# Cross-attention and routed feed-forward: a value-side matrix from 64-row products, values between keys, first normalisation on ScalarE

## The diff under test

Columns of A and rows of B are put in another order: all even heads first, then all odd ones. So a chunk of B comes from 64 rows (even or odd) of the values, and products of an even and an odd chunk alternate on the two halves of the array. The value products and their copies stand between the key products. The first normalisation moves from VectorE to ScalarE (with -mean * rstd from GpSimd), its statistics are spread over the steps, and the loads and the first weight chunks are ordered anew.

```diff
-        vz, o = pview(o, [2, B, HJP], F32)
+        vz, o = pview(o, [3, B, HJP], F32)
...
-        K_BANKS, A_BANKS, V_BANKS, B_BANKS = (0, 1, 6, 7), (2, 3, 4, 5, 0, 1), (3, 4, 5, 6), (3, 4, 5, 6, 3, 4, 5, 6, 0, 1)
+        def head_col(h):
+            return (h % 2 * PAIRS + h // 2) * J
+        def chunk_heads(c, r):
+            base = r * PAIRS * J
+            lo, hi = max(c * P - base, 0), min((c + 1) * P - base, PAIRS * J)
+            return range(lo // J, (hi - 1) // J + 1) if lo < hi else range(0)
+        K_BANKS, A_BANKS, V_BANKS = (4, 5, 6, 7), (0, 1, 2, 3), (4, 5, 6)
+        B_CHUNKS, B_BANKS = (0, 5, 1, 6, 2, 8, 3, 7, 4, 9), (3, 4, 5, 6, 3, 4, 3, 4, 5, 6)
+        S_CUTS = (0, 2, 4, 8, 12, NT)
...
-            sp.dma_start(wv_sb, wv.rearrange("(k p) n -> p k n", p=P)).then_inc(wv_in, 16)
+                    load_wv(0)
+            load_wv(1)
...
+            for c in range(W_PRE - 1):
+                load_w(c)
             load_x_all(2)
...
-                    for b in range(B):
-                        for m in pairs:
-                            mm = pe.matmul(b_bank(c)[:, b], vz[:, m % 2, b, c * P:(c + 1) * P], wo_sb[:, m, :],
+            def b_terms(k, r):
+                return [(k, r, b, m) for b in range(B) for m in chunk_heads(B_CHUNKS[k], r)]
+            def b_product(k, r, b, m, start=False, stop=False):
+                rows, cols = slice(r * DH, (r + 1) * DH), slice(B_CHUNKS[k] * P, (B_CHUNKS[k] + 1) * P)
+                return pe.matmul(b_bank(k)[:, b], vz[rows, m % 3, b, cols], wo_sb[rows, m, :], start=start, stop=stop,
+                                 skip_group_check=True)
+            def make_b(g):
+                at_least(pe, b_lo_ok, (0, 0, 2, 6, 6)[g])
...
+                even, odd = b_terms(2 * g, 0), b_terms(2 * g + 1, 1)
+                rest = b_terms(2 * g, 1)
+                for i in range(len(even)):
+                    end = i == len(even) - 1
+                    mm = b_product(*even[i], start=(i == 0), stop=(end and not rest))
...
+                    mm = b_product(*odd[i], start=(i == 0), stop=end)
...
+                if rest:
+                    pe.wait_ge(half_mm, 1)
+                    for i in range(len(rest)):
+                        mm = b_product(*rest[i], stop=(i == len(rest) - 1))
...
                 if n in (0, 1):
                     scores(n)
-                    if n == 0:
-                        value_side()
                     norm_turn(n + 1)
-                    make_b(*B_CUTS[n:n + 2])
+                    for g in range(3 * n, 3 + 2 * n):
+                        make_b(g)
...
+            for m in range(3):
+                key_side(m)
+            value_side(0)
+            key_side(3)
             pe.wait_ge(con_in, 16)
-            for n in range(A_FIRST, 0):
-                step(n)
-            key_side(A_TURN, PAIRS)
+            norm_turn(0)
+            value_side(1)
+            for m in range(4, PAIRS):
+                key_side(m)
+                value_side(m - 2)
+            for m in (6, 7):
+                value_side(m)
...
+            def normalise(i):
+                at_least(act, x_in[i % 2], (i // 2) * 16)
+                at_least(act, xt_mm, i - 1)
+                act.wait_ge(rstd1, 4 * sum(i >= c for c in S_CUTS[:-1]))
+                src = x_all[:, i] if i < 2 else xbuf[:, i % 2]
+                act.activation(xnb[:, i % 2], src, ACT.Identity, bias=nmr_all[:, i:i + 1],
+                               scale=rstd_all[:, i:i + 1]).then_inc(xn_ok, 1)
...
             def step(n):
+                if n == 0:
+                    w_high(0)
+                    x_high(1)
+                    b_high(0)
+                    w_high(1)
+                    exp(0)
+                    normalise(2)
+                    b_high(1)
+                    b_high(2)
+                    return
+                if n == 1:
+                    w_high(2)
+                    x_high(2)
+                    normalise(3)
+                    w_high(W_PRE - 1)
+                    exp(1)
+                    b_high(3)
+                    b_high(4)
+                    return
...
-                if on(n, 0) and n > 0:
+                if on(n, -2):
+                    normalise(n + 2)
+                if on(n, 0):
                     exp(n)
...
+            act.wait_ge(vz_ok, 1)
+            for m in range(3):
+                key_pair(m)
+            v_even(0)
+            normalise(0)
+            key_pair(3)
+            v_even(1)
+            normalise(1)
+            x_high(0)
+            for m in range(4, PAIRS):
+                key_pair(m)
+                v_even(m - 2)
+            for m in (6, 7):
+                v_even(m)
...
                 if n == 1:
-                    b_low(B_CUTS[1], B_CUTS[1] + 2)
+                    b_low(1)
+                    b_low(2)
+                    dve.wait_ge(xall_in[2], 16)
+                    stats1_of(4, 6)
+                if n == 2:
+                    b_low(4)
...
-                if on(n, -2):
-                    normalise(n + 2)
...
```

More of the change, by code:

```diff
@@ L11 @@
 from contextlib import ExitStack
+import itertools
 import numpy as np
@@ L94, in build @@
         rstd_all = sb("rstd_all", [P, NT], F32)
+        nmr_all = sb("nmr_all", [P, NT], F32)
+        st_all = sb("st_all", [P, 4, 6], F32)
         mhalf = sb("mhalf", [P, NT], F32)
@@ L246, in build @@
         assert max(o, o2) <= ROUTE_END, (o, o2, ROUTE_END)
-        con_in, bc_in, ctx_in, wv_in, mask_in = (sem(n) for n in ("con_in", "bc_in", "ctx_in", "wv_in", "mask_in"))
-        wk_in, wq_in, wo_in, xall_in = sems("wk_in", 2), sems("wq_in", 4), sems("wo_in", 2), sems("xall_in", 3)
+        con_in, bc_in, ctx_in, mask_in = (sem(n) for n in ("con_in", "bc_in", "ctx_in", "mask_in"))
+        wk_in, wq_in, wv_in = sems("wk_in", 2), sems("wq_in", 4), sems("wv_in", 2)
+        wo_in, xall_in, half_mm = sems("wo_in", 2), sems("xall_in", 3), sem("half_mm")
         setup = sem("setup")
@@ L386, in _, with load_w @@
                              wo[g * half:(g + 1) * half].rearrange("(m p) n -> p m n", p=P)).then_inc(wo_in[g], 16)
+            def load_w(c):
+                at_least(sp, w_lo_ok, c - SLOTS + 1)
+                q = w_place(c)
+                sp.dma_start(stage[:, c % SLOTS, :], wt[q // 4, :, q % 4 * QC:(q % 4 + 1) * QC]).then_inc(w_in[c % SLOTS], 16)
+            for c in range(W_PRE - 1):
+                load_w(c)
             load_x_all(2)
@@ L438, in step @@
                     load_w(4 * EARLY + 2)
-            for c in range(W_PRE - 1):
-                load_w(c)
             for n in range(NT + 1):
@@ L497, in head_values @@
                 mm.then_inc(kv_mm, 1)
[L499 to L512, removed]
@@ L514, in value_side, with key_side @@
-            def value_side():
-                pe.wait_ge(wv_in, 16)
-                for m in range(PAIRS):
-                    for r in range(2):
[L518 to L531, removed]
-                    for b in range(B):
-                        for m in pairs:
-                            mm = pe.matmul(b_bank(c)[:, b], vz[:, m % 2, b, c * P:(c + 1) * P], wo_sb[:, m, :],
-                                           start=(b == 0 and m == pairs[0]),
-                                           stop=(b == B - 1 and m == pairs[-1]), skip_group_check=True)
+            def key_side(m):
+                pe.wait_ge(k_ok, PAIRS if m >= 2 else m + 1)
+                pe.wait_ge(wq_in[m // 2], 16)
+                at_least(pe, a_lo_ok, 2 * m - 2)
+                for k in range(KD):
+                    for r in range(2):
+                        rows = slice(r * DH, (r + 1) * DH)
+                        mm = pe.matmul(ps[:, A_BANKS[2 * (m % 2) + r], k * B * J:(k + 1) * B * J],
+                                       wq_sb[rows, m, k * P:(k + 1) * P], kt[rows, m, :], start=(k == 0),
+                                       stop=(k == KD - 1), skip_group_check=True)
+                        if k == KD - 1:
+                            mm.then_inc(a_mm, 1)
@@ new lines, in value_side @@
+            def value_side(m):
+                pe.wait_ge(wv_in[m // (PAIRS // 2)], 16)
+                for r in range(2):
+                    at_least(pe, v_half[r], m - 2)
+                head_values(wv_sb, m, V_BANKS[m % 3])
+            def b_terms(k, r):
[4 more added lines that the diff above has]
+                                 skip_group_check=True)
@@ new lines, in make_b @@
+            def make_b(g):
+                at_least(pe, b_lo_ok, (0, 0, 2, 6, 6)[g])
+                for half in range(2):
+                    pe.wait_ge(wo_in[half], 16)
+                    pe.wait_ge(v_half[half], PAIRS)
+                even, odd = b_terms(2 * g, 0), b_terms(2 * g + 1, 1)
+                rest = b_terms(2 * g, 1)
+                assert len(even) == len(odd)
+                for i in range(len(even)):
+                    end = i == len(even) - 1
```

(123 more changed lines are left out.)

68 lines of the change are left out of this document (27 added, 41 removed).

## The program it belongs to

```python
# x: (2, 1024, 256), context: (2, 77, 256), 16 heads of 64, float32
xn = layernorm(x)
q, k, v = xn @ Wq, ctx @ Wk, ctx @ Wv           # split into 16 heads
attn = softmax(where(mask, -max, q k^T * 64**-0.5))
x = x + (attn @ v) @ Wo + bo
# then: layernorm, top-2 of 9 experts by sigmoid scores, silu(x W1^T) * (x W3^T) @ W2^T, weighted sum
```

## The kernel as it stood

| | |
|---|---|
| median of 3 runs | 441.45 us (439.77 to 442.72) |
| the profiled execution | 439.8 us, span 438.0 us |
| TensorE matmul busy | 408.5 us (93%) |
| VectorE, ScalarE, GpSimd busy | 294.6, 233.4, 253.1 us |
| mean granted TensorE clock | 0.984 |

### One profiled run, no edit

How to read it: one execution, slowest core, us unless ns; L and a number is a source line. 1 busy time by engine, 2 the same in 40 slices (tenths; PEclk the granted TensorE clock), 3 DMA queues, 4 the chain that set the end, 5 groups by cost and what they waited for, 6 DMA issues and landing times.

```text
span 438.0 us, 10047 instructions
## 1 busy us (share of the span) xinstructions
PE 408.5 (93%) x3133; PEld 308.6 (70%) x3133; DVE 294.6 (67%) x719; ACT 233.4 (53%) x407; POOL 253.1 (58%) x187
## 2 busy tenths in 40 slices
PE   8799899999999999677999999999999999999981
PEld 8577577777777787564676777777777777777760
DVE  1868898999999999988879765444444444444320
ACT  3556697888788833406754443444444444444430
POOL 4504799998898974324126554555555555555242
PEclk9999999999999999988999999999999999999996
DMA  8963246766766425117886987999888899888782
GB/s 268 366 245 103 75 133 185 197 192 168 198 186 201 151 70 194 36 49 208 189 153 131 167 140 132 143 139 141 142 140 140 127 144 148 139 138 140 115 103 25
DMA packets 107408, 66.38 MB, mean 152 GB/s; under 512 B 82400, under 2 KB 100704, under 8 KB 107360
## 3 DMA queue, kind: packets, MB, share of 16 engines
q1 hardware_dynamic: 99680, 55.25, 54.1%
q0 software_dynamic: 7680, 10.49, 16.1%
HBM read 36.23 MB, written 9.96 MB: 105 GB/s over the span
## 4 chain that ended last, share of the span: by engine, by line
PE 75%; DVE 13%; DMA 3%; ACT 3%; issue 3%; POOLq 0%; DVEq 0%; POOL 0%; SPq 0%; ACTq 0%
PE ps L744 28%; PE ps L757 14%; PE ps L596 11%; PE ps L573 10%; PE ps L584 3%; PE ps L495 2%; PE ps L568 2%; DMA work<-work 2%; PE ps L534 1%; DVE w_all L1014 1%; DVE work L1059 1%; PE ps L542 1%; DVE work L1068 1%; DMA stage<-in_wt 1%; DMA work<-xn_rows,idx_all 1%
## 5 line engine op out<-in xcount | busy, mean ns | idle before, releaser
L744 PE MATMUL ps<-w_all,work 128*128 x960 | 151.6, 315 | 1.0 <-DVE w_all L1117 0.6
L744 PEld LDWEIGHTS ps<-w_all,work 128*128 128x128 f16 x960 | 94.1, 99 | 48.9 <-issue 1.7
L1546 POOL DMA_INDIRECT out_rows<-work,idx_all x40 | 63.3, 1584 | 94.4 <-ACT work L940 84.5
L1386 DVE SCALAR_TENSOR_TENSOR work<-ps,work 128x352 f32<-128x352 f32 x80 | 41.4, 523 | 67.9 <-PE ps L744 65.9
L757 PE MATMUL ps<-w_all,work 128*128 x680 | 80.8, 273 | 2.6 <-DMA work<-work 2.6
L757 PEld LDWEIGHTS ps<-w_all,work 128*128 128x128 f16 x680 | 66.1, 98 | 13.8 <-issue 3.5
L1525 POOL DMA_INDIRECT work<-xn_rows,idx_all x40 | 54.1, 1351 | 32.7 <-DVE work L1379 11.8
L1473 POOL TENSOR_TENSOR w_all<-stage,w_all 128x1088 f16<-128x1088 f32 x28 | 63.1, 2253 | 13.8 <-ACT w_all L827 13.8
L935 ACT ACTIVATE work<-work 128x704 f16<-128x704 f32 x40 | 31.6, 789 | 61.7 <-DVE work L1386 59.8
L929 ACT ACTIVATE work<-ps 128x352 f32<-128x352 f32 x80 | 36.2, 461 | 43.1 <-PE ps L744 42.6
L573 PE MATMUL ps<-w_all 128*128 128x462 f16 (+1 forms) x288 | 57.4, 336 | 0.0
(11 more groups left out here) (146 smaller groups left out, 542.7 us busy)
## 6 DMA issues: line engine op xcount, KB each, us to landing
stage<-in_wt SPq DMA_DIRECT2D x36, 544.0 KB, 4.4
work<-in_x SPq DMA_DIRECT2D x30, 128.0 KB, 3.7
out_rows<-work SPq DMA_DIRECT2D x18, 128.0 KB, 4.5
xn_rows<-work SPq DMA_DIRECT2D x18, 128.0 KB, 4.2
w_all<-in_x SPq DMA_DIRECT2D x1, 1536.0 KB, 14.2
work<-work SPq DMA_TRANSPOSE x79
w_all<-in_wk SPq DMA_DIRECT2D x2, 512.0 KB, 5.1
w_all<-in_wq SPq DMA_DIRECT2D x4, 256.0 KB, 6.7
```

What stands on the lines that cost most here:

```text
L744: mm = pe.matmul(ps[:, c, 0:half], xt[:, t % 2, block, :], weights(wbase + off, half), start=(k == 0 and n == 0), stop=(k == KD - 1 and n ...
L1386: dve.scalar_tensor_tensor(out=sg[:, t % 2, cols], in0=ps[:, 2 + c, 0:HID // 2], scalar=1.0 / SP_W, in1=sg[:, t % 2, cols], op0=ALU.mult, ...
L1546: pool.indirect_dma_start(out=acc, out_offset=bass.IndirectOffsetOnAxis(ap=idx_all[:, t:t + 1], axis=0), in_=yb[:, t % 2], in_offset=None, ...
```

## Forecast, written ahead of the run

Setup was taken as bound by key-side copies, then the value block, then the value-side matrix; steps by TensorE. About 2.5 us plus 3.6 us, some 6 us, less 1 to 1.5 given back, gave 436.8 us, range 433.4 to 441.0.

## Timing with the edit

New time over old: 0.9952, so close to no change.

The changed kernel takes 439.14 us (median of 20 runs, 437.25 to 441.96) against 440.87 us for the kernel before in the same sessions (20 runs): a ratio of 0.9952, with a 95% interval of 0.9934 to 0.9969. That is 1.7 to 2.1 us less, where 4.6 us were forecast. The profiled execution took 441.96 us, the longest of the twenty, while the profile of before is of an execution near its shortest (439.8 us). So the two spans (440.1 and 438.0 us) can't be compared as they stand; stretches of them can.

The account below looks back on a forecast made before the run.

Parts of the forecast that it names:

- The value products, out of their block and into TensorE's gaps: Setup: the separate 5.3 us value block goes, its copies add about 2.5 to 3 us among key copies; net gain 2.5 us.
- The pairs of 64-row products, which make B: Setup, value-side matrix: a pair costs about one full product, so 52 turns make 11.6 us instead of 15.2, 3.6 us less.
- 1 to 1.5 us given back at the last evictions: Setup's end: evicting the last chunks stands on ScalarE behind two weight conversions and the exponential, costing 1 to 1.5 us.
- The steps neither gain nor lose: Steps of about 9 us after setup: bound by TensorE (9.97 of 10 us), gaining nothing from the lighter VectorE.
- The rival: Steps: ScalarE makes TensorE wait 0.6 us in each of some twelve, ending about 444 us; slower by over 1%, 0.12.
- The experts, taken as unchanged: Expert stage: no term of its own; the change was said to act in the first 60 us.

## Review

### Why the prediction was right in direction and too large

The time, 439.14 us, lies in the range of 433.4 to 441.0, and the kernel became faster as forecast, but by 0.5% instead of 1.05%. The main cause of the gain is the value products, taken out of their block and set between the key products. With them alone put back in a block the kernel took 444.39 us, by the ratios 0.95% of the time more than the changed kernel, and its experts started 2.8 us later. The forecast 4.6 us were not reached since the saving of the half-height products, the largest term, did not show in the time, and since the steps (by some 0.75 us) and the expert stage behind them took longer.

- **The value products, out of their block and into TensorE's gaps: net gain of 2.5 us.** About right. The block's 5.3 us went, tile 0's scores began 3.1 us later (23.31 against 20.22 us), and the value-side matrix B started 2.1 us earlier than before the change (27.28 against 29.39 us). It started 3.3 us earlier than in the changed kernel with the block put back, of which 2.8 us reached the first expert product; but there it also started 1.3 us later than before the change, so not all of that is the block's.
- **The pairs of 64-row products, which make B: 3.6 us less.** This is the step that failed. The mechanism was right: B's 100 half-height instructions take 12.1 us against 15.0 us for 68 of full height, so the pairs run side by side and save TensorE 2.9 us. But the prediction put that saving on the path, and it lies for the most part beside it: about half reached tile 0's probability transposes, and none that the runs resolve reached the end. From 29 us on, ScalarE (9.94 of 10 us busy from 30 to 40 us) and VectorE set the pace with evictions, weight conversions and softmax, and TensorE waits for them. With full-height products put back alone the kernel took 438.72 us, ratio 0.9947 against 0.9952 (the difference is known to some 1.5 us), and its experts started no later.
- **1 to 1.5 us given back at the last evictions.** Seen, in part: TensorE waits 0.9 and 1.1 us at tile 0's probability transposes, but in the kernel before it already waited 0.7 and 0.6 us for VectorE in the same stretch. It is the same limit that took the pairs' worth, so it should have capped the sum instead of being a deduction from it.
- **The statistics, spread over the steps, which the sum gave nothing.** From B's first product to tile 0's transposes the changed kernel took 17.2 us and the kernel before 20.4; with full-height products it still took only 18.7. The 1.6 us left may be VectorE's, which ran the statistics of four tiles there in place of twelve. No run tests it. At these transposes the lead was 5.2 us (44.52 against 49.74 us): that it came near the sum of the prediction is luck, since one term was too large and another left out.
- **ScalarE's normalisation, which the sum gave nothing of its own.** With it put back on VectorE, together with the wait that keeps GpSimd's mask conversion off tile 0's, the kernel took 441.54 us, as long as the kernel before (0.9998) and 2.0 us more than the changed one. Tile 1's still met the conversion and took 2.19 us; in the kernel before it had taken 1.11 us in place of 0.40 for the same reason. The experts started 0.8 us later; where the rest of the 2.0 us went is not settled.
- **The steps neither gain nor lose.** They lost about 0.75 us: GpSimd's two late turns of statistics (1.8 us each) stand ahead of a weight split, and the weight load and ScalarE's conversion behind it come late. Without these turns eight steps took 71.90 us, as before the change (71.85); with them 72.6 to 73.3. The rival, that ScalarE's added normalisation makes TensorE wait 0.6 us in each of twelve steps, did not come: eight steps took 72.5 us with the normalisation on VectorE.
- **The experts, taken as unchanged.** The lead was 3.7 us at the first expert product (197.57 against 201.28 us), close to the 4.6 us forecast, and only about 2 us by the run times. (One profile each; two profiles of the kernel before differ by 2.8 us at this mark.) The stretch between tiles 1 and 5 of the experts took 22.7 us in two profiles of the kernel before and 23.6 to 27.2 us in all eight with the change. In the one pair compared closely the difference was 0.5 us in a weight load, 1.4 us in a transpose and 1.5 us of half clock behind the wait. The 32 tiles behind took the same 175.12 us, and the last two tiles and the last product another 2.1 us more, 1.7 of them at half clock. The profile of the changed kernel was of its slowest execution, so a typical one loses less.

Why the experts took longer is open for the most part. One candidate is real: two new arrays, together 160 bytes a partition, move the work area, and this shift alone, put into the kernel before, cost it 0.83% (444.24 us). The transposes' 256-byte packets took 24 to 25 ns where the work area stood before the change and 27 to 28 ns when it was shifted by 160 or 192 bytes. The Trainium skill, DMA: Bandwidth & Descriptors, section How a descriptor splits into AXI transactions, says that a transaction starts at a multiple of 256 bytes, and that a descriptor which doesn't start at one begins with a transaction from the boundary below it. Worked out from that, a 256-byte packet off such a multiple takes two transactions and not one; the traces agree in direction, if the work area stood at such a multiple, which no profile shows. Yet with the arrays moved behind the work area, so that all buffers stand where they stood before, the changed kernel took 439.08 us, ratio 0.9945 against 0.9952, which is no gain that the runs resolve. What the profiles show of the shift is 0.45 us at the last two tiles, in all eight with it and none of the three without. So the shift explains the transposes' packets but not, by these runs, the lost lead. A dependence on the chip, on the changed order of transfers or on chance stays possible.

### What to carry to other kernels

A shorter product is worth its time only where the next thing on the chain waits for TensorE; where the eviction behind it sets the pace, credit the saving up to that engine's own time and no further. When a small array is added, see whether it shifts the buffers that transfers use, and compare transfer times as well as instruction times; here the same shift cost one kernel 0.83%, and taking it out of another gained nothing that could be measured. When one part of a change is undone, put back the waits that belonged to it.

### What was not expected of the hardware

- A normalisation of 128 x 256 float32 on VectorE took 0.41 us alone and 3.49 us when it started 0.02 us after a conversion of 3.36 us on GpSimd, ending 0.15 us after that; two others, started within such a conversion, took 2.19 and 1.11 us and ended 0.14 and 0.15 us after it. The Trainium skill, SBUF — State Buffer, section SBUF: two separate sides, says that VectorE in some of its modes and GpSimd share a pair of ports that the one who starts first holds for its whole instruction; these times agree. On ScalarE the same operation took 0.59 us, also in the midst of the conversion (from 16.87 us, the conversion ran from 15.45 to 18.80 us).
- 160 unused bytes a partition in front of the work area cost the kernel before 0.83% (444.24 against 441.02 us).
- TensorE's granted clock fell from 2.4 to 1.2 GHz for 3 us or more at a time in every profile (10 us at the most before the end): always in or near the routing stage and at the end, and in six of the eleven elsewhere too. Those in the setup and in the middle of the experts came in or right behind a wait of TensorE, such as 0.9 and 1.1 us ahead of a fall at 46 us or 2.0 us ahead of one at 239 us; but the same waits stood in other profiles without a fall. A spell cost 1.5 us for 41 expert matmuls and 1.7 us for the last 17. So two single profiles can differ by as much as the change is worth.
